# Attention plus mixture of experts: the attention batches unrolled, expert tiles of 128 slots

### What does this kernel compute?

```python
xn = _layernorm(x)                                    # (32, 256, 128)
# attention, 16 heads of 8 features
scores = (einsum('bhqd,bhkd->bhqk', Qh, Kh) + einsum('bhqd,qkd->bhqk', Qh, rel_k)) / scale
attn = softmax(where(causal, scores, -1e9))
s = (einsum('bhqk,bhkd->bhqd', attn, Vh) + einsum('bhqk,qkd->bhqd', attn, rel_v)) @ W_o + b_o
# experts: top 2 of 8 per token
h1 = relu(einsum('th,ehf->etf', xt, w1) + b1[:, None, :])      # 128 -> 512
out_e = einsum('etf,efh->eth', h1, w2) + b2[:, None, :]        # 512 -> 128
g = silu(einsum('eth,te->th', out_e, mask))
return x + s * g
```

### What does the change do?

In the attention stage all bodies from b = -3 to 33 are written out, with batch numbers known when the program is built. The rows of padding are scattered in every fourth body instead of every second, as there are 8 such scatters instead of 16. Expert tiles have 128 slots: `expert_tiles(32)` is 136 instead of 72, so 17,408 padded slots instead of 18,432. A tile's first layer is four products with 128 moving columns in one PSUM bank, and all four are evicted on ACT; the hardware loop of the expert stage stays.

```diff
--- before.py
+++ after.py
@@ -34,7 +34,7 @@
 NEXP = 8
 FC = FFN // P
 TOPK = 2
-SLOT_T = 256
+SLOT_T = 128
 RING = 8
 PADS = RING * SLOT_T // P
 EPS = 1e-5
@@ -607,22 +607,18 @@
     MAX_STEPS = [(1, 0), (1, 1), (0, 0), (1, 2), (1, 3), (0, 1)]
     EXP_STEPS = [(0, 0), (0, 1), (1, 0), (0, 2), (0, 3), (1, 1)]
     NS = len(MAX_STEPS)
+    PAD_EVERY = NB // PADS
     NCST = 6 + 1 + 2 * (2 + NEAR) + 2 + 2
     hd = "p (h d) -> p h d"
 
     def pipeline(eng, body):
 
-        def one(b, hb, u, known):
+        def one(b, hb, u):
             body(lambda k: (b + k, (u + k) % 2, hb + (u % 2 + k) // 2, (u + k) % 4),
-                 {k: known is None or 0 <= known + k < NB for k in range(-3, 5)})
-
-        for b in range(-3, 4):
-            one(b, b // 2, b % 4, b)
-        with eng.Fori(1, NB // 4 - 1) as j:
-            for u in range(4):
-                one(j * 4 + u, j * 2 + u // 2, u, None)
-        for b in range(NB - 4, NB + 2):
-            one(b, b // 2, b % 4, b)
+                 {k: 0 <= b + k < NB for k in range(-3, 5)})
+
+        for b in range(-3, NB + 2):
+            one(b, b // 2, b % 4)
 
     with nc.Block() as block:
         @block.sync
@@ -738,12 +734,13 @@
                         for t in range(TT):
                             nc.gpsimd.indirect_dma_start(xd, bass.IndirectOffsetOnAxis(ap=stage_pos[:, t, s:s + 1], axis=0),
                                                          stage[:, s, t, :], None).then_inc(scattered, 16)
-                if on[0] and u % 2 == 0:
-                    if on[-2]:
-                        pool.wait_ge(pad_out, hb * 16)
-                    nc.gpsimd.tensor_copy(pad_row[:, E:].bitcast(U32), pad_dest[:, bass.ds(hb, 1)]).then_inc(pad_ready, 1)
-                    nc.gpsimd.tensor_copy(pad_at[:], pad_pos[:, bass.ds(hb, 1)]).then_inc(pad_ready, 1)
-                    pool.wait_ge(pad_ready, hb * 2 + 2)
+                if on[0] and b % PAD_EVERY == 0 and b // PAD_EVERY < PADS:
+                    i = b // PAD_EVERY
+                    if i > 0:
+                        pool.wait_ge(pad_out, i * 16)
+                    nc.gpsimd.tensor_copy(pad_row[:, E:].bitcast(U32), pad_dest[:, i:i + 1]).then_inc(pad_ready, 1)
+                    nc.gpsimd.tensor_copy(pad_at[:], pad_pos[:, i:i + 1]).then_inc(pad_ready, 1)
+                    pool.wait_ge(pad_ready, i * 2 + 2)
                     pool.sem_inc(stage_ready, 1)
                     nc.gpsimd.indirect_dma_start(xd, bass.IndirectOffsetOnAxis(ap=pad_at[:], axis=0), pad_row[:], None
                                                  ).then_inc(pad_out, 16)
@@ -1253,7 +1250,7 @@
     y_second = sb("y_second", [P, HELD * GT, E])
     yd = nc.dram_tensor("outputs_dram", [TOPK * N + PADS * P, E], F32, kind="Internal").ap()
     ps_x = [bank(f"ps_turn{i}") for i in range(2)]
-    ps_h = [[bank(f"ps_h{i}{j}") for j in range(2)] for i in range(2)]
+    ps_h = [bank(f"ps_h{i}") for i in range(2)]
     ps_y = [bank(f"ps_y{i}") for i in range(2)]
 
     w_in = sem("w_in")
@@ -1265,7 +1262,6 @@
     x_cp = sem("x_cp")
     h_ps = sem("h_ps")
     h_act = sem("h_act")
-    h_dve = sem("h_dve")
     y_ps = sem("y_ps")
     y_cp = sem("y_cp")
     y_taken = sem("y_taken")
@@ -1305,14 +1301,14 @@
                 if on(2):
                     n, u, q = at(2)
                     if on(2 - RING):
-                        sp.wait_ge(y_out[u], q * 32)
+                        sp.wait_ge(y_out[u], q * TS * 16)
                     sp.dma_start(slots[u][:], xd.rearrange("(n p) e -> p n e", p=P)[:, bass.ds(n * TS, TS), :]
                         ).then_inc(slots_in[u], 16)
 
             pipeline(sp, body)
             sp.dma_start(x_all[:], x_t).then_inc(x_in, 16)
             for i in range(RING):
-                sp.wait_ge(y_out[i], NTILE // RING * 32)
+                sp.wait_ge(y_out[i], NTILE // RING * TS * 16)
             for g in range(OUT_G):
                 ts = slice(g * GT, (g + 1) * GT)
                 if g >= HELD:
@@ -1356,16 +1352,14 @@
                     pe.wait_ge(w_cp, n + 1)
                     if on(-1):
                         pe.wait_ge(h_act, n - 1)
-                        pe.wait_ge(h_dve, n - 1)
                     for f in range(FC):
-                        last = nc.tensor.matmul(ps_h[u % 2][f // 2][:, f % 2 * SLOT_T:(f % 2 + 1) * SLOT_T],
+                        last = nc.tensor.matmul(ps_h[u % 2][:, f * SLOT_T:(f + 1) * SLOT_T],
                                                 w_cur[u % 4][:, f * P:(f + 1) * P], xT[u % 2][:], start=True, stop=True,
                                                 skip_group_check=True)
                     last.then_inc(h_ps, 1)
                 if on(0):
                     n, u, q = at(0)
                     pe.wait_ge(h_act, n + 1)
-                    pe.wait_ge(h_dve, n + 1)
                     if on(-2):
                         pe.wait_ge(y_cp, n - 1)
                     for t in range(TS):
@@ -1391,8 +1385,8 @@
                     act.wait_ge(h_ps, n + 1)
                     if on(-1):
                         act.wait_ge(y_ps, n - 1)
-                    for f in range(2):
-                        last = nc.scalar.activation(hT[u % 2][:, f, :], ps_h[u % 2][0][:, f * SLOT_T:(f + 1) * SLOT_T],
+                    for f in range(FC):
+                        last = nc.scalar.activation(hT[u % 2][:, f, :], ps_h[u % 2][:, f * SLOT_T:(f + 1) * SLOT_T],
                                                     ACT.Relu, bias=w_cur[u % 4][:, B1 + f:B1 + f + 1])
                     last.then_inc(h_act, 1)
 
@@ -1416,15 +1410,6 @@
                     e = dve.value_load(tile_expert[0:1, bass.ds(n, 1)], min_val=0, max_val=NEXP - 1)
                     nc.vector.tensor_copy(w_cur[u % 4][:], w_all[:, bass.ds(e, 1), :].rearrange("p a w -> p (a w)")
                         ).then_inc(w_cp, 1)
-                if on(1):
-                    n, u, q = at(1)
-                    dve.wait_ge(h_ps, n + 1)
-                    if on(-1):
-                        dve.wait_ge(y_ps, n - 1)
-                    for f in range(2, 4):
-                        last = nc.vector.tensor_scalar(hT[u % 2][:, f, :], ps_h[u % 2][1][:, (f - 2) * SLOT_T:(f - 1) * SLOT_T],
-                                                       w_cur[u % 4][:, B1 + f:B1 + f + 1], 0.0, ALU.add, ALU.max)
-                    last.then_inc(h_dve, 1)
                 if on(0):
                     n, u, q = at(0)
                     dve.wait_ge(y_ps, n + 1)
```

### What does the profiler show before the change?

How to read it: one execution, slowest core, us unless ns; L and a number is a source line. 1 busy time by engine, 2 the same in 40 slices (tenths; PEclk the granted TensorE clock), 3 DMA queues, 4 the chain that set the end, 5 groups by cost and what they waited for, 6 DMA issues and landing times. The chain is left out here.

```text
span 1074.7 us, 25985 instructions
## 1 busy us (share of the span) xinstructions
PE 891.4 (83%) x8662; PEld 712.5 (66%) x8662; DVE 687.9 (64%) x1665; ACT 503.6 (47%) x920; POOL 537.0 (50%) x814
## 2 busy tenths in 40 slices
PE   2381499999989999999899999981999999999910
PEld 2380366776757676677666676651899999999910
DVE  6338357787757878787587877850555555555537
ACT  1020336777657666667466767560233333333311
POOL 0000326666646666667366666660365555555520
PEclk9999999999989999999799999995899999999965
DMA  8520133435335444434344434416222222222679
GB/s 208 138 78 0 45 113 99 135 112 141 105 92 144 114 130 112 130 106 137 82 123 123 126 114 128 125 60 190 63 70 73 71 71 69 69 74 71 207 181 302
DMA packets 155000, 121.73 MB, mean 113 GB/s; under 512 B 16411, under 2 KB 137019, under 8 KB 154939
## 3 DMA queue, kind: packets, MB, share of 16 engines
q1 hardware_dynamic: 143418, 101.19, 34.2%
q0 software_dynamic: 9216, 18.97, 5.4%
q10 hardware_dynamic: 2304, 0.72, 0.3%
HBM read 67.55 MB, written 52.50 MB: 112 GB/s over the span
## 5 line engine op out<-in xcount | busy, mean ns | idle before, releaser
L915 DVE TENSOR_REDUCE far_top<-ps_max 128x4 f32<-128x1024 f32 (+1 forms) x192 | 234.5, 1222 | 82.5 <-PE ps_max L1094 56.1
L767 ACT ACTIVATE probs<-ps_exp 128x1024 f32<-128x1024 f32 x192 | 196.7, 1024 | 181.2 <-PE ps_exp L1114 142.1
L1337 POOL DMA_INDIRECT outputs_dram<-y_sb,slots x144 | 156.1, 1084 | 147.6 <-DVE y_sb L1432 123.3
L739 POOL DMA_INDIRECT slots_dram<-stage,stage_pos x128 | 126.5, 988 | 60.1 <-issue 38.6
L1373 PEld LDWEIGHTS ps_y<-w_cur,hT 128*128 128x128 f32 x1152 | 139.8, 192 | 3.7
L1373 PE MATMUL ps_y<-w_cur,hT 128*128 128x128 f32 x1152 | 140.1, 275 | 0.0
L1361 PE MATMUL ps_h<-xT,w_cur 128*128 128x256 f32 x576 | 138.0, 383 | 0.6 <-ACT xT L1388 0.6
L1361 PEld LDWEIGHTS ps_h<-xT,w_cur 128*128 128x128 f32 x576 | 104.9, 192 | 12.4 <-ACT xT L1388 0.9
L1395 ACT ACTIVATE hT<-ps_h,w_cur 128x256 f32<-128x256 f32 x144 | 60.5, 471 | 100.1 <-PE ps_h L1361 100.1
L703 POOL TENSOR_TENSOR pv_near<-near_v,p_near 128x128 f32<-128x128 f32 x192 | 71.0, 402 | 52.7 <-ACT p_near L828 52.3
L1136 PE MATMUL ps_ctx<-probs,v_aug 128*32 128x256 f32 x1024 | 83.2, 397 | 0.0
(11 more groups left out here) (152 smaller groups left out, 1680.0 us busy)
## 6 DMA issues: line engine op xcount, KB each, us to landing
parts_dram<-parts SPq DMA_DIRECT2D x64, 384.0 KB, 5.0
q_st<-parts_dram SPq DMA_DIRECT2D x64, 192.0 KB
k_st<-parts_dram SPq DMA_DIRECT2D x64, 192.0 KB
slots<-slots_dram SPq DMA_DIRECT2D x72, 129.0 KB, 2.2
stage<-xn_dram SPq DMA_DIRECT2D x64, 128.0 KB, 3.2
xn_dram<-xn_chunk SPq DMA_DIRECT2D x16, 256.0 KB, 2.0
y_first<-outputs_dram SPq DMA_DIRECT2D x8, 512.0 KB, 7.3
y_second<-outputs_dram SPq DMA_DIRECT2D x8, 512.0 KB, 7.2
```

What stands on the lines that cost most here:

```text
L739: nc.gpsimd.indirect_dma_start(xd, bass.IndirectOffsetOnAxis(ap=stage_pos[:, t, s:s + 1], axis=0), stage[:, s, t, :], None).then_inc(scatt ...
L767: nc.scalar.activation(probs[s][:], ps_exp[:], ACT.Exp, scale=RS).then_inc(exp_done, 1)
L915: nc.vector.tensor_reduce(far_top[:, t, w * g:w * g + w], ps_max[:].rearrange("p (h k) -> p h k", h=w), AX.X, ALU.max).then_inc(max_rd, 1)
L1337: nc.gpsimd.indirect_dma_start(yd, bass.IndirectOffsetOnAxis(ap=slots[u][:, t, E:].bitcast(U32), axis=0), y_sb[u][:, t, :], None).then_inc ...
```

### How long did it take before?

| | |
|---|---|
| time, median of 3 runs (lowest to highest) | 1086.02 us (1062.26 to 1087.16) |
| time of the profiled execution | 1076.55 us |
| its span | 1074.7 us |
| PE busy | 891.4 us (83%) |
| DVE / ACT / POOL busy | 687.9 / 503.6 / 537.0 us |
| PE busy in 130 to 650 us (attention) | 492.06 of 520 us, granted clock 0.96 |
| PE busy in 800 to 950 us (experts) | 150.00 of 150 us, granted clock 1.00 |
| DVE copy of `w_cur` (L1417) | x72, 763 ns each |
| POOL indirect DMA of `outputs_dram` (L1337) | x144, 1084 ns each |
| instruction queues q8 and q14 | 43 and 19 packets, 0.70 and 0.15 MB |

### What was expected?

The prediction took TensorE to bound attention and experts: from the profiled 1076.55 us, -25 (attention written out) - 11 (expert tiles) + 2 (routing tables) gave about 1042 us. It predicted 1041 us, range 1024 to 1061.

### What happened to the run time?

The kernel now needs 0.62% more time.

The changed kernel takes 1077.21 us (median of 42 runs, 1067.03 to 1090.35) against 1072.25 us for the kernel before (median of 42 runs, 1060.96 to 1104.17). The ratio is 1.0062 with a 95% interval of 1.0041 to 1.0082: a little slower, where 1041 us had been forecast. The profiled execution took 1077.70 us, its span is 1075.9 us.

A forecast was written before the change was run, and what follows sets the result against it.

The forecast's parts named there:

- TensorE bounds both stages: Attention and experts: TensorE is busy for 492 of 520 us in attention and without a gap in the experts.
- The loop costs stalls of about 4 us at back edges: Attention loop: two stalls of 4.18 and 3.94 us, at the first and fourth back edge, about half the loop's cost.
- Writing the attention loop out is worth 25 us: Attention: the loop costs 1.40 us per body, some 33 us over 24 bodies; 25 us of it was taken as gain.
- An expert tile takes 1.89 us, so the stage gains 11 us: Experts: 136 tiles of 128 slots at 1.89 us are 257 us, against 72 x 3.73 = 269 us.
- Wider routing tables cost 2 us: Ahead of attention: the wider routing tables cost some 2 us, by estimate.
- That written-out code would stall for its instructions: Strongest rival: one stall of about 8 us every four bodies, nine in all, about 1115 us; slower had 0.08.
- That the ring of 8 buffers, or DVE's copy, would bind the experts at 2.1 us per tile: Milder rival, experts: ring's reload or DVE's copy makes tiles 2.1 us instead of 1.89, 1070 us; within 2% had 0.12.
- the sum itself, -25 - 11 + 2: Whole kernel: attention -25, experts -11, routing tables +2 us, from the profiled 1076.55 to about 1042 us.
- spread by the number of such stalls: Kernel before: the spread of its runs, 1062 to 1087 us, looks like a differing number of back-edge stalls.

### Why was the prediction wrong?

**The main cause.** The change made attention's store of `parts` slower, by moving a tile. `tile_expert` and the padding tables changed their size, so `parts` moved by 192 bytes and its 512-byte rows no longer began at a multiple of 256 bytes. A packet then took 41.0 ns instead of 32.1. With 320 unused bytes of SBUF in front, which put `parts` back on a multiple of 256, and nothing else changed, the kernel took 1056.06 us, 0.983 of the time before (0.9755 to 0.9906), where the change as it stands has 1.0062. The same bytes behind `k_st` did as much, 0.9847. With the old tile size, and so the old addresses, the written-out attention had 0.9908; with the loop and the new tiles, 1.0223; putting only the DRAM address back left 1.0067. In every kernel with `parts` off the multiple the attention's 512-byte packets, of which the store of `parts` makes three in four, took 38.5 to 38.9 ns on average, in every other 32.3 to 32.5. That the store of `parts` is the slow one, and not another transfer of a tile that moved with it, rests on the packet records; no run moved `parts` alone.

How 9 ns per packet become 21 us is read from attention's bodies 4 to 27, which took 423.1 us after the change and 403.1 with the 320 bytes in front. The store moves 1536 such packets per body over 16 engines, so 1536 x 8.9 / 16 = 0.85 us more engine time per body, an estimate from the packet records. The loads of `q_st` and `k_st` are issued behind the store, and PE waits for `k_st`: 18 waits of 17.7 us in all instead of 15 of 9.6. That is 8 of the 20 us. The other 12 are matmuls at a lower clock: the same instructions kept PE busy for 402.8 us at a granted clock of 0.96 instead of 391.1 at 0.99. Behind a wait of 1.62 us, for example, TensorE was granted half its clock (0.50 from 326 to 330 us, 1.2 instead of 2.4 GHz). Of the nine stretches at half clock in these bodies six began within 2 us after the end of a wait of more than 1 us, but a wait of 1.89 us was followed by none; that the longer waits brought the lower clock is likely and was not tested by itself.

The Trainium skill, "DMA: Bandwidth & Descriptors", section "How a descriptor splits into AXI transactions", says that a transaction has to start at a multiple of 256 bytes, and that what is fetched ahead of a descriptor's start still costs beats (steps of 32 bytes); by its rule a 512-byte row at such a multiple is 16 beats and one that begins 192 bytes past it 22, an estimate of 1.38 times. The trace agrees in direction, with a smaller size: 41.0 / 32.1 = 1.28. Only these two places within 256 bytes were tried, so that 256 is the step that counts is not shown by runs.

**Step by step.**

- *TensorE bounds both stages.* Nearly so in attention. PE was 95% busy there, but it waited for the load of `k_st` in most bodies, so the DMA chain had hardly any slack: 12.4 us of waits for it stood in the trace before. So a slowdown of one store came through.
- *The loop costs stalls of about 4 us at back edges (the jumps from its end to its start), and written-out code has none.* Right in kind. No kernel with written-out attention shows such a stall, and the attention loop with the 128-slot tiles shows three (11.5 us in all). Just as two of these stalls begin in the kernel before (295.9 and 515.3 us), pairs of 16 KB packets start on the instruction queue, at 295.7 and 295.9 and at 514.5 and 515.0 us. The Trainium skill, "Runtime: NRT & Kernel Launch", section "Instruction fetch mechanics", says that a taken branch can force a fetch before execution goes on; the trace agrees, though two of the five back edges stalled here, not all.
- *Writing the attention loop out is worth 25 us.* Mis-sized. Written out alone, with nothing moved, the kernel took 1058.28 us against 1072.07, so 14 us by medians and 10 by the ratio of 0.9908. The forecast took 17.03 us, the mean of two bodies, as the pace of written-out code and one execution with two stalls as the loop's; written out alone, bodies 4 to 27 took (642.51 - 237.82) / 23 = 17.60 us each. That execution of 1076.55 us, from which the sum starts, also lay 4 us above the median of the kernel before, 1072.25 us over 42 runs.
- *An expert tile takes 1.89 us, so the stage gains 11 us.* The tile was right, 1.90 us; the stage gained 271.8 - 268.2 = 3.6 us. What was left out is the loop's back edge: DVE's copy of the weights then starts 0.93 us behind the bias add instead of 0.54, and PE, with which it just keeps up, waits: two tiles take 0.36 us more, at 15 back edges 5.4 us. With the expert stage written out as well these delays are gone and the stage takes 264.6 us, only 3.6 less, as its first tiles and a few later ones took longer there. The rest lies mainly in the first tiles, where two steps take 3.71 and 2.85 us.
- *Wider routing tables cost 2 us.* This term was worked out from no row, and no run shows it: attention's first score matmul starts at 132.55 us, before at 134.16.
- *The rivals.* That written-out code would stall for its instructions: it did not, as PE shows no wait on "issue" before attention's score matmuls in any such kernel. That the ring of 8 buffers, or DVE's copy, would bind the experts at 2.1 us per tile: the ring did not, and the copy did only at the back edges.
- *The step that failed* is the sum itself, -25 - 11 + 2. It counted what the change does in each stage and took all else as it stood, so the moved store, worth 21 us (1077.21 against 1056.06 us with `parts` put back), was put at nothing. Its two gains were also mis-sized: 14 us by medians instead of 25, and 3.6 instead of 11. With these two alone the kernel would take 1072.25 - 14 - 4 = 1054 us, near the 1056.06 measured with `parts` put back; the moved store took them back and more.

### What carries over to other kernels?

A change of any size in a tile allocated early moves everything behind it. Before a forecast, look up the addresses of the tiles that DMAs move in short rows, and keep such tiles where they were fast, here on a multiple of 256 bytes; 320 bytes of padding were worth 2%. When a stage slows that the change should not touch, compare the share of DMA time per MB and the packets by size, before and after; put old sizes back one by one until it returns.

### What was not expected of the hardware?

A 512-byte packet of the store of `parts` took 32.1 ns from a multiple of 256 bytes in SBUF and 41.0 ns from 192 bytes past one, with the same count; putting the DRAM addresses back changed nothing. More than half of what that cost (12 of 20 us) stood in the trace as matmuls at a lower granted clock, and less than half as waiting. And of the loop's five back edges only two stalled in the profiled execution of the kernel before; whether its runs, from 1060.96 to 1104.17 us, spread by the number of such stalls was not tested.
